# One GpSimd division and one VectorE reciprocal for both heads of a slot

**Profile.** How to read it: one execution, slowest core, us unless ns; L and a number is a source line. 1 busy time by engine, 2 the same in 40 slices (tenths; PEclk the granted TensorE clock), 3 DMA queues, 4 the chain that set the end, 5 groups by cost and what they waited for, 6 DMA issues and landing times.

```text
span 1161.4 us, 26086 instructions
## 1 busy us (share of the span) xinstructions
PE 1091.4 (94%) x9264; PEld 884.4 (76%) x9264; DVE 724.8 (62%) x1894; ACT 816.2 (70%) x2593; POOL 505.4 (44%) x560
## 2 busy tenths in 40 slices
PE   5989999999999999999999999999999999999778
PEld 4777788887778787887778787787777878777555
DVE  6768667666665666646676566756666476645542
ACT  5767777876676777766778677877778567757543
POOL 2334444444453444534444344544545344434432
PEclk9989999999999999999999999999999999989885
DMA  9310000000000000000000000000000000000000
GB/s 243 91 40 2 1 2 5 1 2 7 5 1 13 1 1 5 1 7 7 2 5 2 7 7 5 1 7 7 2 5 1 6 1 2 1 6 2 1 6 7
DMA packets 13558, 15.15 MB, mean 13 GB/s; under 512 B 3252, under 2 KB 11192, under 8 KB 13432
## 3 DMA queue, kind: packets, MB, share of 16 engines
q1 hardware_dynamic: 12776, 11.19, 3.8%
q10 hardware_dynamic: 656, 2.31, 0.6%
HBM read 12.18 MB, written 1.31 MB: 12 GB/s over the span
## 4 chain that ended last, share of the span: by engine, by line
PE 74%; ACT 11%; DVE 7%; issue 5%; SPq 1%; DMA 1%; POOL 0%; ACTq 0%; DVEq 0%
PE o_bank L1077 14%; PE s_bank L1034 13%; PE t_bank L1049 12%; PE pa L987 9%; PE y_bank L1095 6%; PE pb L987 5%; ACT prob L543 5%; ACT pT L557 3%; PE pa L995 3%; DVE nmax L713 3%; PE pb L1163 2%; PE pb L995 2%; PE pa L1175 1%; DMA row<-in_rows 1%; ACT qk_hi L569 1%
## 5 line engine op out<-in xcount | busy, mean ns | idle before, releaser
L459 POOL TENSOR_TENSOR prob<-prob,rinv 128x512 f32<-128x512 f32 (+2 forms) x448 | 430.2, 981 | 612.1 <-DVE rinv L721 593.7
L543 ACT ACTIVATE prob<-s_bank,nmax 128x256 f32<-128x256 f32 (+2 forms) x832 | 382.9, 472 | 251.6 <-DVE nmax L713 216.1
L713 DVE TENSOR_REDUCE nmax<-s_bank 128x2 f32<-128x512 f32 (+1 forms) x384 | 246.6, 684 | 150.7 <-PE s_bank L1034 149.7
L557 ACT ACTIVATE pT<-t_bank 128x512 f32<-128x512 f32 (+1 forms) x448 | 228.3, 570 | 36.1 <-PE t_bank L1049 35.2
L1049 PE MATMUL t_bank<-ident,prob 128*128 128x128 f32 (+2 forms) x1664 | 222.9, 276 | 2.6 <-POOL prob L459 2.6
L1049 PEld LDWEIGHTS t_bank<-ident,prob 128*128 128x128 f32 (+2 forms) x1664 | 191.2, 144 | 12.2 <-issue 5.6
L1077 PE MATMUL o_bank<-pT,val_buf 128*64 128x256 f32 x1280 | 174.3, 393 | 13.8 <-ACT pT L557 13.7
L543 ACT ACTIVATION_READ_ACCUMULATOR prob<-s_bank,nmax 128x1 f32 (+1 forms) x832 | 168.6, 203 | 0.0
L783 DVE TENSOR_TENSOR qk_lo<-pa,qk_hi 128x512 fp32r<-128x512 f32 x155 | 107.1, 691 | 57.5 <-ACT qk_hi L569 57.0
L721 DVE RECIPROCAL rinv<-rsum 128x2 f32<-128x2 f32 (+1 forms) x448 | 68.6, 161 | 102.7 <-ACT prob L543 100.6
L1077 PEld LDWEIGHTS o_bank<-pT,val_buf 128*64 128x64 f32 x1280 | 77.8, 136 | 66.2 <-ACT pT L557 26.2
(11 more groups left out here) (234 smaller groups left out, 1869.8 us busy)
## 6 DMA issues: line engine op xcount, KB each, us to landing
wo<-in_w_o SPq DMA_DIRECT2D x2, 800.0 KB, 13.7
xs<-in_x SPq DMA_DIRECT2D x8, 160.0 KB, 2.3
second_buf<-in_w_main ACTq DMA_DIRECT2D x2, 640.0 KB, 4.3
out<-o_sb SPq DMA_DIRECT2D x8, 160.0 KB, 1.9
second_buf<-in_w_ctx SPq DMA_DIRECT2D x1, 960.0 KB, 13.7
second_buf<-in_w_rem ACTq DMA_DIRECT2D x2, 480.0 KB, 5.4
ctx_in<-in_ctx SPq DMA_DIRECT2D x8, 96.0 KB, 2.0
wf<-in_w_f SPq DMA_DIRECT2D x1, 400.0 KB
```

Source lines behind the costliest of these rows:

```text
L459: pool.tensor_tensor(p, p, r, ALU.mult).then_inc(sems["norm_ready"], 1)
L543: last = act.activation(prob[0:min(q, P), i % RING, t * k:t * k + k], s_bank[i % 2][0:min(q, P), t * TOK:t * TOK + k], ACT.Exp, bias=nmax[ ...
L557: act.activation(pT[:, i % RINGT, :, 0:q], src, ACT.Copy).then_inc(sems["pT_ready"], 1)
L713: dve.tensor_reduce(nmax[:, i % RINGT, :], s_bank[i % 2][:, :].rearrange("p (t k) -> p t k", t=2)[:, :, 0:k], AX.X, ALU.max, negate=True). ...
```

**Old kernel.**

| | before |
|---|---|
| median of 3 runs | 1164.78 us (1163.35 to 1167.52) |
| profiled execution | 1163.39 us, span 1161.4 us |
| mean granted TensorE clock | 0.973 |
| TensorE busy | 1091.4 us (94%) |
| ScalarE busy | 816.2 us (70%) |
| VectorE busy | 724.8 us (62%) |
| GpSimd busy | 505.4 us (44%) |
| chain that ended last | PE 74%, ACT 11%, DVE 7%, issue 5% |

**Computes.**

```python
x = cross_attention(layer_norm(x, g1, be1), layer_norm(x, g1, be1), wq1, wk1, wv1, wo1, bo1) + x
x = cross_attention(layer_norm(x, g2, be2), context, wq2, wk2, wv2, wo2, bo2) + x
x = geglu_ff(layer_norm(x, g3, be3), w_ff1, b_ff1, w_ff2, b_ff2) + x
# cross_attention: 20 heads
scores = einsum('bhnd,bhmd->bhnm', q, k) * SCALE
out = einsum('bhnm,bhmd->bhnd', softmax(scores), v)     # then @ wo + bo
# second block: 8 heads of 20
hs = _mha(x @ Wq, enc @ Wk, enc @ Wv)                   # "enc": 252 keys
ca_hs1 = _mha(ca_q1[:, indices, :], x, x)               # "ca": 96 distinct query rows
out = (hs + _mha(ca_hs1 @ Wq, ca @ Wk_ca, ca @ Wv_ca)) @ Wout + b_out + x
```

**Change tried.** VectorE waits until the exponentials of both heads of a slot are done and inverts both sets of sums with one reciprocal. GpSimd waits for that one and multiplies both heads in one instruction, over an operand with one more dimension (the head). The counts of `recip_ready` and `norm_ready` go up once per slot, no longer once per head, so the transposes of either head wait for the division of both. The rows of a layer norm (two instructions for each half of the tokens), of which one half stood ahead of each head's reciprocal, now both stand ahead of the one.

```diff
@@ GpSimd
             def normalise(i):
                 ...
-                pool.wait_ge(sems["recip_ready"], i + 1)
+                pool.wait_ge(sems["recip_ready"], i // 2 + 1)
+                heads, inverses = slice(i % RING, i % RING + 2), slice(i % RINGT, i % RINGT + 2)
                 if kind == "ca":
-                    p = prob[0:q, i % RING, 0:k]
-                    r = rinv[0:q, i % RINGT, 0:1].to_broadcast([q, k])
+                    p = prob[0:q, heads, 0:k]
+                    r = rinv[0:q, inverses, 0:1].to_broadcast([q, 2, k])
                 else:
-                    p = prob[:, i % RING, 0:2 * k].rearrange("p (t k) -> p t k", t=2)
-                    r = rinv[:, i % RINGT, :].rearrange("p (t o) -> p t o", o=1).to_broadcast([P, 2, k])
+                    p = prob[:, heads, 0:2 * k].rearrange("p r (t k) -> p r t k", t=2)
+                    r = rinv[:, inverses, :].rearrange("p r (t o) -> p r t o", o=1).to_broadcast([P, 2, 2, k])
                 pool.tensor_tensor(p, p, r, ALU.mult).then_inc(sems["norm_ready"], 1)
@@ GpSimd, loop over the slots
-                for u in slot.units:
-                    normalise(u)
+                if slot.units:
+                    normalise(slot.units[0])
@@ VectorE
             def inverse(i):
                 ...
-                dve.wait_ge(sems["exp_done"], i + 1)
-                dve.reciprocal(rinv[0:q, i % RINGT, 0:t], rsum[0:q, i % RINGT, 0:t]).then_inc(sems["recip_ready"], 1)
+                heads = slice(i % RINGT, i % RINGT + 2)
+                dve.wait_ge(sems["exp_done"], i + 2)
+                dve.reciprocal(rinv[0:q, heads, 0:t], rsum[0:q, heads, 0:t]).then_inc(sems["recip_ready"], 1)
@@ VectorE, loop over the slots
-                due = [(k, slot.due(f"rows{k}")) for k in range(3) if slot.due(f"rows{k}") is not None]
-                for n, u in enumerate(slot.units):
-                    for k, b in due:
-                        ln_rows(k, b, n)
-                    inverse(u)
+                for k in range(3):
+                    if slot.due(f"rows{k}") is not None:
+                        ln_rows(k, slot.due(f"rows{k}"), 0)
+                        ln_rows(k, slot.due(f"rows{k}"), 1)
+                if slot.units:
+                    inverse(slot.units[0])
@@ TensorE
             def transposes(i):
                 ...
-                pe.wait_ge(sems["norm_ready"], i + 1)
+                pe.wait_ge(sems["norm_ready"], i // 2 + 1)
```

**Estimate beforehand.** TensorE was taken to bound the kernel almost everywhere. 2 to 3 us gained from VectorE, less 1 to 2 us given back at the end, summed to about -1 us: 1164.0 us, range 1160.0 to 1167.5.

**After the run.**

| | before | changed |
|---|---|---|
| median of 20 runs each | 1164.46 us (1161.83 to 1176.58) | 1176.05 us (1167.80 to 1180.94) |
| profiled execution | 1163.39 us, span 1161.4 us | 1175.41 us, span 1173.6 us |
| mean granted TensorE clock of it | 0.973 | 0.968 |
| span less TensorE's busy time | 70.0 us | 73.9 us |
| VectorE busy | 724.8 us | 713.8 us |

What follows compares the result with a forecast made beforehand.

Steps and rivals of the forecast that it cites:

- TensorE bounds the kernel, and transposes hardly wait for the division: Whole program: TensorE busy 94% of the span, losing only 2.6 us, in two places, to transposes waiting for GpSimd's division.
- The slack of 2.7 us between division and transposes: In a filled slot: division ended at 705.89, transposes began at 708.56, absorbing a pair ending up to 0.8 us later.
- The first head's division now waits for the second head's exponentials: Start of GpSimd's division in each slot: the pair starts up to 0.9 us later, ends up to 0.8 us later.
- 36 us leave VectorE, and 2 to 3 us of that are gained: VectorE: half of 448 reciprocals go; most becomes waiting for ScalarE's high half, 10 to 20 slots gain 0.16 us each.
- At the end 1 to 2 us are lost: Last slot's transposes wait for both divisions, about 1 us; four small-attention slots in the tail lose perhaps 0.3 us each.
- The norm's rows are free where they stand: Layer norm's rows on VectorE: they stand in time in which VectorE waits for exponentials either way.
- The strongest rival: Short-fill slots: later divisions hold up transposes, 0.8 us in some eight slots, giving 1170 us; chance of slower 0.18.

**Why the prediction was wrong.**

The forecast was 1164.0 us, about the same as before; the kernel takes 1176.05 us, a ratio of 1.0082 (1.0061 to 1.0102).

**The main cause** has two parts of nearly the same size, and both act on TensorE, which bounds the kernel. The means of the two kernels lie 8.9 us apart. TensorE's granted clock accounts for 4.9 us of this: it was 0.9661 on average over 20 runs of the changed kernel and 0.9708 over 64 of the kernel before, and all runs together show 1.04 us for each 0.001. The other 4.0 us remain when both kernels are compared at one clock, 0.970.

The 4.0 us come with the merged division. With the division alone merged the kernel took 4.0 us more at equal clock (1173.51 us in all). In the profiles of all six kernels with a merged division TensorE idles 73.6 to 77.4 us, in those of the five without it 70.0 to 71.0. The stretch that sets them apart is the last 190 us, where few fills are left: TensorE idles 25.0 to 27.4 us there against 23.3 to 24.0, and from 1000 us on its transposes wait 2.1 to 4.0 us for the division against 0 to 0.7. The first head's transposes must now wait until both heads are divided. A smaller part lies at the start: with the merges only from about 110 us on, 2.7 of the 4.0 us remained.

The clock's part comes at least with the merged reciprocal: with that merged and the division left for each head, the kernel took 0.4 us more at equal clock, but its clock was 0.9648 against 0.9702 beside it, and it took 1173.91 us in all.

Step by step:

- *TensorE bounds the kernel, and transposes hardly wait for the division.* Right of the kernel before: TensorE is busy 94%, and this wait is 2.6 us, all of it in the first 30 us. With the merged division it is 2.8 to 7.3 us in six profiles.
- *The slack of 2.7 us between division and transposes takes up the later division, so GpSimd stays off the path but for 1 to 2 us at the end.* This is the step that failed for the 4.0 us, the division's cost. The slack was read in a filled slot, and there it held: from 133 to 975 us TensorE idles 24.8 to 25.6 us with the merged division and 24.4 to 25.5 without. It doesn't hold behind that, as said above. And the transposes aren't the only ones that feel GpSimd. VectorE's small instructions are held up beside its longer one: the 24 variance instructions take 638 ns each and no longer 365, and near 425 us a product of 32 columns takes 0.89 us in place of 0.19 and ends with GpSimd's addition. Row maxima, exponentials and their transposed copy follow late, and TensorE waits 0.78 us in place of 0.36. Such waits are small in all: between 110 and 1000 us TensorE waits 19.8 to 19.9 us for these copies with the merged division and 18.6 to 19.4 us without.
- *The first head's division now waits for the second head's exponentials.* True, but not what costs: the merged reciprocal with a division for each head has this late start too, and takes 0.4 us more at equal clock.
- *36 us leave VectorE, and 2 to 3 us of that are gained.* Mis-sized, and the gain didn't come. The reciprocals fell by 29.5 us, 68.6 to 39.1, as one of four columns costs 177 ns against 162 for two. The time freed was to turn into a longer wait for ScalarE's high half; that wait stayed (57.9 and 57.7 us), and the reciprocals' own wait for the exponentials grew, from 100.6 to 121.6 us. VectorE's busy time fell by only 11.0 us; 9.4 us went back into three groups of small instructions beside GpSimd's. With the merged reciprocals alone TensorE idled 71.0 us against 70.0.
- *At the end 1 to 2 us are lost.* The right mechanism, under-sized. TensorE idles 2.9 us more behind 975 us (26.7 against 23.8), and its transposes wait three times for the division from 1000 us on, 2.1 us in all, where they didn't wait before. The last of these waits, in the last slot of the changed kernel, is 0.48 us here and 2.35 us with the division alone merged, where the transposes ran at 2.4 GHz and so were ready sooner.

```profile
1160.05 1.95 PE L1053 MATMUL t_bank<-ident,prob 128*128 128x128 f32 x8
1160.55 1.87 POOL L461 TENSOR_TENSOR prob<-prob,rinv 128x1008 f32<-128x1008 f32 x1 [3.77 <-DVE rinv L724]
1162.47 1.62 PE L1053 MATMUL t_bank<-ident,prob 128*128 128x128 f32 x8 [0.48 <-POOL prob L461]
```

- *The norm's rows are free where they stand.* Right: with them alone moved the ratio was 0.9998 (0.9967 to 1.0028).
- *The clock* wasn't in the sum at all, and this is the omission that cost the other 4.9 us. The page of before had a flat clock row between the first 100 us and the last 150, and I took it as a constant of the kernel. In the profiled run of the changed kernel the clock falls to 1.2 GHz at 665, 805 and 945 us for 6.8 us each time, at 2.3 to 2.8 us apiece; in other runs it falls elsewhere, with the merged reciprocal alone mostly behind 1000 us. With 32 products added in lightly filled slots of the changed kernel the mean clock is 0.9738. So the lost clock is a cost of its own, and can be taken away while the merges stay.
- *The strongest rival* (later divisions hold up the transposes of slots with short fills, 1170 us) had the right side and part of the mechanism, in three or four slots near the end and not in eight: 2.1 to 4.0 us of waits. Its reason was off, as the late start alone costs 0.4 us and the joint end the rest, and it had nothing of the clock.

**What stays open** is why the merges lower the clock. It isn't a pause of TensorE, at the one place looked at closely: it is busy 9.80 us of the 10.00 ahead of the fall at 665 us, in both kernels, with 81 and 82 products and no wait over 0.20 us, and the clock falls in one alone. A shift in time alone doesn't do it either, as far as two delays tell: 2.0 and 2.9 us put once into the kernel before left its clock at 0.9740 and 0.9713. With the merges only from about 110 us on the kernel took 1172.84 us at a clock of 0.9674. That the merged division alone lowers the clock (0.9674 in ten runs that scatter from 0.959 to 0.975) is likely and not shown; for the merged reciprocal the runs show it, and its 0.0054 alone is already more than the 0.0047 of the whole change, so the parts don't add up. How much of the idle time near the end is lost and how much only changes with the clock is open too.

**What to carry to other kernels.**

A slack read in a full slot doesn't hold in the slots that have little else to do: before two instructions become one, look at the thin slots, where the first item's consumer will wait for both. Look also at which small VectorE instructions run beside the longer one, since they can be held to its end. Where TensorE bounds a kernel, put the granted clock of every run beside its time and compare kernels at equal clock, and don't take the place of a clock dip from one profile; here equal clocks split a loss of 8.9 us into two parts of like size. A gain forecast from an engine that isn't the bottleneck should be close to nothing unless a wait of the bottleneck ends on it.

**What the runs showed of the hardware.**

- TensorE's clock can fall with no pause ahead of it. At 665.3 us of the changed kernel it went from 2.4 to 1.2 GHz after 10 us in which TensorE was busy 9.80 us and waited 0.20 us at most. The Trainium skill, page "TensorE: Matmul & The Clock Gate", section "Why this matters for your kernels", gives idle gaps between bursts of matmuls as what makes the throughput drop in mid-kernel. By that rule nothing would fall here; the measurement decides, and in this kernel the clock also falls behind a stretch in which TensorE was hardly idle.
- The clock differs from run to run of one program: 0.962 to 0.973 in 20 runs of the changed kernel, with 13 us between the fastest and the slowest. The Trainium skill, page "TensorE: Matmul & The Clock Gate", section "Part 1: The HAM clock gate (the "warmup" mystery)", says that the clock's monitor runs on its own and doesn't start anew with a kernel, so that one kernel differs between runs. It says so of the start of a kernel; the clocks here differ in that way, but no run shows the reason.
- A small VectorE instruction can be held until the GpSimd instruction beside it ends. Near 663 us of the changed kernel the variance of two columns begins just after a division and ends with it (663.89 against 663.87), in the timeline:

```profile
662.83 1.04 POOL L461 TENSOR_TENSOR prob<-prob,rinv 96x512 f32<-96x512 f32 x1 [3.87 <-DVE rinv L724]
662.95 0.94 DVE L750 TENSOR_SCALAR var_e<-mv_ln 128x2 f32<-128x2 f32 x1
```

Not every one is: at 425.28 and 425.49 us of the changed kernel a reduction of 96x32 and a reciprocal of 96x8 took 0.17 and 0.20 us, while the division ran until 425.74.

- One GpSimd product over 128x1024 takes 1.89 us, and two over 128x512 took 2.04 us back to back: merging gains 0.15 us per slot on an engine that had the time to spare.
